# One-core gated attention and FFN kernel: a float32 first projection after matmuls on the identity, values kept first in DVE's last slot, another order at the end, and weights dequantised in tiles 3 to 6

### Which function is being tuned?

```python
def reference(x, ctx, g_xattn, g_ffn, Wq, bq, Wk, bk, Ws, bs_, weight_q, scales_and_zeros):
    # instance_norm and _layernorm both normalise over the last axis (512)
    q = _layernorm(x, axis=-1)
    qp = einsum('oc,bcn->bon', Wq, instance_norm(q)) + bq[None, :, None]
    kp = einsum('oc,bcm->bom', Wk, instance_norm(ctx)) + bk[None, :, None]
    sp = einsum('oc,bcm->bom', Ws, ctx) + bs_[None, :, None]
    attn = softmax(einsum('bcn,bcm->bnm', qp, kp), axis=-1)
    mean = einsum('bnm,bvm->bvn', attn, sp)
    mean_sq = einsum('bnm,bvm->bvn', attn, sp * sp)
    std = sqrt(relu(mean_sq - mean * mean))
    x = x + tanh(g_xattn[0]) * (instance_norm(ctx) * std + mean)
    w = (weight_q - 8.0) * scales + zeros          # by groups of 128 inputs
    return x + tanh(g_ffn[0]) * (_layernorm(x, axis=-1) @ w.T)
```

### What does the change do?

- PE multiplies the identity by itself 12 times before anything else, and then projects tile 0 with one float32 product for the queries and one for the keys, in place of three float32r products each. The hi and lo halves of tile 0's inputs are no longer made; the counts of their semaphores shift by one. DVE splits the projection weights after it has normalised both inputs.
- DVE keeps the values (`keep_values`) at the head of the extra work of slot 3 instead of at its end.
- The FFN weights are dequantised in tiles 3, 4, 5 and 6, one group of 128 inputs in each, instead of two in tile 6 and two in tile 7.
- At the end, DVE instead of POOL scales the context of tile 1, and does scaling, residual and statistics one tile after the other; PE transposes the first y in the midst of the last value product; ACT makes the first y and its hi half before later roots.

```diff
--- before.py
+++ after.py
@@ -34,6 +34,8 @@
     GROUPS = weight_q_t.shape[0] // P
     PAIRS = JC
     SBANKS = 4
+    WEIGHTS_AT = (3, 4, 5, 6)
+    WARM_UP = 12
     LAST = CHUNKS * TILES
     DMA = 16
     assert 2 * C == P and N == 512 and CHUNKS % SBANKS == 0
@@ -235,11 +237,17 @@
 
                 hi, lo, hi_done, lo_done, done = (
                     (x_hi, x_lo, x_hi_done, x_lo_done, q_done), (c_hi, c_lo, c_hi_done, c_lo_done, k_done))[which]
-                pe.wait_ge(hi_done, t + 1)
-                pe.wait_ge(lo_done, t + 1)
+                pe.wait_ge(hi_done, t)
+                pe.wait_ge(lo_done, t)
                 pe.matmul(into[:, :], w_qk_hi[:, which, :], hi[:, :], start=True, stop=False)
                 pe.matmul(into[:, :], w_qk_hi[:, which, :], lo[:, :], start=False, stop=False)
                 pe.matmul(into[:, :], w_qk_lo[:, which, :], hi[:, :], start=False, stop=True).then_inc(done, 1)
+
+            def project_whole(which, into):
+
+                whole, whole_done, done = ((xn[:, :], xn_done, q_done), (CTX[:, 0, :], ctxn_done, k_done))[which]
+                pe.wait_ge(whole_done, 1)
+                pe.matmul(into[:, :], w_qk[:, which, :], whole, start=True, stop=True).then_inc(done, 1)
 
             def scores(t, p):
 
@@ -295,12 +303,15 @@
                                      start=True, stop=True)
                 last.then_inc(s_done, 1)
 
-            pe.wait_ge(w_split, 1)
-            project(0, 0, proj_bank)
-            project(0, 1, pv_bank)
+            pe.wait_ge(ident_ready, 1)
+            for _ in range(WARM_UP):
+                pe.matmul(turn_bank[0][:, 0:P], ident[:, :], ident[:, :], start=True, stop=True)
+            pe.wait_ge(params_loaded, DMA)
+            project_whole(0, proj_bank)
+            project_whole(1, pv_bank)
             scores(0, 0)
             scores(0, 1)
-            pe.wait_ge(ident_ready, 1)
+            pe.wait_ge(w_split, 1)
 
             for t, p in slots:
                 if following(t, p, 2):
@@ -320,11 +331,6 @@
                     weigh(t - 1, p // 2, 2 * (p % 2) + 1)
                 if p == 2:
                     value_product(t)
-            for b in range(2):
-                for i in range(JC):
-                    weigh(TILES - 1, b, i)
-
-
             def turn_y(u):
                 pe.wait_ge(y_done, u + 1)
                 if u >= 2:
@@ -351,7 +357,11 @@
                 mm.then_inc(ffn_done, 1)
 
             pe.wait_ge(exp_done, LAST)
-            turn_y(0)
+            for b in range(2):
+                for i in range(JC):
+                    weigh(TILES - 1, b, i)
+                    if (b, i) == (1, 1):
+                        turn_y(0)
             turn_y(1)
             pe.wait_ge(ffn_hi_done, GROUPS)
             pe.wait_ge(ffn_lo_done, GROUPS)
@@ -405,10 +415,6 @@
             act.wait_ge(params_loaded, DMA)
             act.copy(w_qk_hi[:, :, :], w_qk).then_inc(w_hi_ready, 1)
             act.activation(tanh_g[:, :], gates, ACT.Tanh).then_inc(gates_ready, 1)
-            for part, whole, whole_done, part_done in ((x_hi, xn[:, :], xn_done, x_hi_done),
-                                                       (c_hi, CTX[:, 0, :], ctxn_done, c_hi_done)):
-                act.wait_ge(whole_done, 1)
-                act.copy(part[:, :], whole).then_inc(part_done, 1)
             keep_hi(0, 0, proj_bank)
             keep_hi(0, 1, pv_bank)
             exponential(0, 0, 0)
@@ -447,15 +453,15 @@
 
 
             root(1)
+            root(2)
             keep_sums(TILES - 2, 1)
-            root(2)
             root(3)
+            normalise_y(0)
+            keep_sums(TILES - 1, 0)
+            normalise_y(1)
+            keep_y_hi(0)
             root(4)
-            keep_sums(TILES - 1, 0)
-            normalise_y(0)
-            normalise_y(1)
             keep_sums(TILES - 1, 1)
-            keep_y_hi(0)
             keep_y_hi(1)
             normalise_y(2)
             root(5)
@@ -514,8 +520,9 @@
                 else:
                     dve.wait_ge(rstd_done, t + 1)
                 if which == 0:
+                    if t > 1:
+                        dve.wait_ge(x_lo_done, t - 1)
                     if t > 0:
-                        dve.wait_ge(x_lo_done, t)
                         dve.wait_ge(q_done, t)
                     dve.tensor_scalar(xn[:, :], X[:, t, :], mean_var[:, 0, 0:1], rstd[:, 0:1],
                                       ALU.subtract, ALU.mult).then_inc(xn_done, 1)
@@ -624,15 +631,10 @@
 
             statistics(0)
             normalise(0, 0)
+            normalise(0, 1)
             dve.wait_ge(w_hi_ready, 1)
             dve.tensor_tensor(w_qk_lo[:, :, :], w_qk, w_qk_hi[:, :, :].bitcast(F32),
                               ALU.subtract).then_inc(w_split, 1)
-            normalise(0, 1)
-            dve.wait_ge(x_hi_done, 1)
-            dve.tensor_tensor(x_lo[:, :], xn[:, :], x_hi[:, :].bitcast(F32), ALU.subtract).then_inc(x_lo_done, 1)
-            dve.wait_ge(c_hi_done, 1)
-            dve.tensor_tensor(c_lo[:, :], CTX[:, 0, :], c_hi[:, :].bitcast(F32),
-                              ALU.subtract).then_inc(c_lo_done, 1)
             keep_lo(0, 0, proj_bank)
             keep_lo(0, 1, pv_bank)
             statistics(1)
@@ -654,6 +656,9 @@
                         reciprocal(*following(t, p, 1), b)
                 if p < 2 and t + 1 < TILES:
                     keep_lo(t + 1, p, proj_bank)
+                if p == 3:
+                    keep_values(t, 0)
+                    keep_values(t, 1)
                 if t + 2 < TILES:
                     if p == 0:
                         statistics(t + 2)
@@ -661,12 +666,11 @@
                         normalise(t + 2, 0)
                     if p == 3:
                         normalise(t + 2, 1)
-                else:
-                    g = (t - TILES + 2) * (GROUPS // 2) + p // 2
-                    if p % 2 == 0:
-                        scale_weights(g)
-                    else:
-                        weights_hi(g)
+                if t in WEIGHTS_AT:
+                    if p == 1:
+                        scale_weights(WEIGHTS_AT.index(t))
+                    if p == 3:
+                        weights_hi(WEIGHTS_AT.index(t))
                 if t >= 2:
                     if p == 1:
                         with_mean(t - 2)
@@ -675,24 +679,19 @@
                         variance(t - 2)
                     if p == 3:
                         relu(t - 2)
-                if p == 3:
-                    keep_values(t, 0)
-                    keep_values(t, 1)
-
-            dve.wait_ge(root_done, 1)
-            dve.tensor_tensor(CTX[:, 0, :], CTX[:, 0, :], VAR[:, 0, :], ALU.mult).then_inc(scaled_done, 1)
-            after_attention(0)
-            row_statistics(0)
-            after_attention(1)
-            finish_statistics(0)
-            row_statistics(1)
-            finish_statistics(1)
+
+            for u in range(2):
+                dve.wait_ge(root_done, u + 1)
+                dve.tensor_tensor(CTX[:, u, :], CTX[:, u, :], VAR[:, u, :], ALU.mult).then_inc(scaled_done, 1)
+                after_attention(u)
+                row_statistics(u)
+                finish_statistics(u)
             with_mean(TILES - 2)
             square_mean(TILES - 2)
+            variance(TILES - 2)
+            relu(TILES - 2)
             after_attention(2)
-            variance(TILES - 2)
             row_statistics(2)
-            relu(TILES - 2)
             finish_statistics(2)
 
 
@@ -742,8 +741,9 @@
                 whole, hi, lo, hi_done, lo_done, used = (
                     (xn[:, :], x_hi, x_lo, x_hi_done, x_lo_done, q_done),
                     (CTX[:, t, :], c_hi, c_lo, c_hi_done, c_lo_done, k_done))[which]
-                pool.wait_ge(hi_done, t + 1)
-                pool.wait_ge(used, t)
+                pool.wait_ge(hi_done, t)
+                if t > 1:
+                    pool.wait_ge(used, t)
                 pool.tensor_tensor(lo[:, :], whole, hi[:, :].bitcast(F32), ALU.subtract).then_inc(lo_done, 1)
 
             def normalise_probs(t, p, b):
@@ -801,19 +801,18 @@
                         split_lo(t + 2, 0)
                     if p == 3:
                         split_lo(t + 2, 1)
-                else:
-                    g = (t - TILES + 2) * (GROUPS // 2) + p // 2
-                    if p % 2 == 0:
-                        dequantise(g)
-                    else:
-                        weights_lo(g)
+                if t in WEIGHTS_AT:
+                    if p == 2:
+                        dequantise(WEIGHTS_AT.index(t))
+                if t - 1 in WEIGHTS_AT and p == 0:
+                    weights_lo(WEIGHTS_AT.index(t - 1))
 
 
             def scale_context(u):
 
                 pool.wait_ge(root_done, u + 1)
-                if u == 1:
-                    pool.wait_ge(scaled_done, 1)
+                if u == 2:
+                    pool.wait_ge(scaled_done, 2)
```

(3 more changed lines are left out.)

### What does the profiler show before the change?

The page is one execution under the profiler, slowest core; times in us unless marked ns, Lnnn a source line. Parts: engine busy times, 40 slices in busy tenths (PEclk is TensorE's granted clock), DMA queues, the critical chain, the costliest instruction groups (busy, mean ns, idle before and its releaser), DMA issues.

```text
span 190.6 us, 2772 instructions
## 1 busy us (share of the span) xinstructions
PE 168.4 (88%) x816; PEld 106.4 (56%) x816; DVE 149.0 (78%) x336; ACT 125.0 (66%) x270; POOL 117.0 (61%) x143
## 2 busy tenths in 40 slices
PE   0367986999999999999999999999997985999993
PEld 0244763566556556655565565656455434776881
DVE  3669979847797888798788979797684889999741
ACT  2326796677778596778759696877779846534510
POOL 2206857727853674677287457869997775898200
PEclk9999999999999999999999999999999999999998
DMA  5935469202000100100020001001000000012312
GB/s 193 343 118 150 180 228 396 98 0 55 0 3 0 55 2 0 26 33 3 0 58 0 0 0 55 0 3 55 2 0 0 5 0 0 0 55 98 122 59 110
DMA packets 5870, 11.94 MB, mean 63 GB/s; under 512 B 608, under 2 KB 736, under 8 KB 5856
## 3 DMA queue, kind: packets, MB, share of 16 engines
q1 hardware_dynamic: 5856, 11.77, 18.1%
HBM read 9.67 MB, written 2.10 MB: 62 GB/s over the span
## 4 chain that ended last, share of the span: by engine, by line
PE 63%; DVE 21%; issue 5%; POOL 4%; ACT 2%; DMA 2%; SPq 0%; DVEq 0%; ACTq 0%
PE pv_bank L280 20%; PE score_bank L255 13%; PE turn_bank L267 11%; PE proj_bank L240 4%; PE proj_bank L294 3%; DVE neg_max L548 3%; PE score_bank L345 3%; PE score_bank L349 2%; PE score_bank L346 2%; DVE X L594 2%; DMA params_sb<-in_params 2%; PE proj_bank L242 2%; PE proj_bank L241 2%; DVE values L585 2%; DVE stats L600 2%
## 5 line engine op out<-in xcount | busy, mean ns | idle before, releaser
L753 POOL TENSOR_SCALAR probs<-probs,rden 128x512 f32<-128x512 f32 x64 | 49.5, 786 | 24.1 <-DVE rden L555 24.0
L280 PE MATMUL pv_bank<-probs_t,values 128*128 128x512 f32 x120 | 56.4, 594 | 0.5 <-ACT VAR L397 0.5
L548 DVE TENSOR_REDUCE neg_max<-score_bank 128x1 f32<-128x512 f32 x64 | 43.2, 680 | 14.3 <-PE score_bank L255 14.2
L381 ACT ACTIVATE probs<-score_bank,neg_max 128x512 f32<-128x512 f32 x64 | 43.9, 699 | 4.4 <-DVE neg_max L548 4.1
L388 ACT COPY probs_t<-turn_bank 128x512 f32<-128x512 f32 x64 | 34.4, 591 | 7.8 <-PE turn_bank L267 7.8
L267 PE MATMUL turn_bank<-ident,probs 128*128 128x128 f32 x256 | 35.0, 281 | 1.0 <-ACT probs_t L388 1.0
L267 PEld LDWEIGHTS turn_bank<-ident,probs 128*128 128x128 f32 x256 | 29.3, 143 | 9.7 <-issue 5.8
L280 PEld LDWEIGHTS pv_bank<-probs_t,values 128*128 128x128 f32 x120 | 20.7, 191 | 16.0 <-issue 16.0
L255 PE MATMUL score_bank<-k_hi,q_hi 64*128 64x512 f32 x64 | 17.0, 527 | 3.7 <-DVE k_lo L541 2.5
L255 PEld LDWEIGHTS score_bank<-k_hi,q_hi 64*128 64x128 f32 x64 | 6.5, 197 | 21.0 <-issue 19.4
L396 ACT COPY MEAN<-pv_bank 64x512 f32<-64x512 f32 x15 | 8.7, 579 | 13.8 <-PE pv_bank L280 13.8
(11 more groups left out here) (98 smaller groups left out, 290.8 us busy)
## 6 DMA issues: line engine op xcount, KB each, us to landing
X<-in_x SPq DMA_DIRECT2D x8, 256.0 KB, 2.8
CTX<-in_context SPq DMA_DIRECT2D x8, 256.0 KB, 3.0
ctx_now<-in_context SPq DMA_DIRECT2D x8, 256.0 KB, 2.6
sz<-in_scales_zeros SPq DMA_DIRECT2D x4, 512.0 KB, 7.8
out<-result SPq DMA_DIRECT2D x8, 256.0 KB, 2.0
w_int<-in_weight_q_t SPq DMA_DIRECT2D x1, 1024.0 KB, 5.4
params_sb<-in_params SPq DMA_DIRECT2D x1, 226.0 KB, 4.3
```

The costliest lines, as they stand in the source:

```text
L280: mm = pe.matmul(sums_bank(t, b)[:, :], values[t % 2][:, i, b, :, :].rearrange("p a c -> p (a c)"), probs_t[t % 2][b][:, i, :], start=(i = ...
L381: act.activation(probs[c % SBANKS][:, :], score_bank[c % SBANKS][:, :], ACT.Exp, bias=neg_max[:, c:c + 1], accum_out=den[:, c:c + 1]).then ...
L548: dve.tensor_reduce(neg_max[:, c:c + 1], score_bank[c % SBANKS][:, :], AX_X, ALU.max, negate=True).then_inc(max_done, 1)
L753: pool.tensor_scalar(probs[c % SBANKS][:, :], probs[c % SBANKS][:, :], rden[:, c:c + 1], 1.0, ALU.mult, ALU.mult).then_inc(probs_done, 1)
```

### What were the times without the change?

| | before |
|---|---|
| device time, median of 3 (lowest to highest) | 191.76 us (191.51 to 194.28) |
| the profiled execution: its own time / its span | 192.41 us / 190.6 us |
| PE busy | 168.4 us (88%) |
| DVE busy | 149.0 us (78%) |
| ACT busy | 125.0 us (66%) |
| POOL busy | 117.0 us (61%) |
| chain that ended last | PE 63%, DVE 21%, issue 5%, POOL 4% |

### What happened to the run time?

The kernel now needs 3.1% less time.

The changed kernel takes 186.87 us (median of 4 executions, 185.59 to 188.07), the kernel before 192.59 us in the same series: a ratio of 0.969, with a 95% interval from 0.963 to 0.976. It is 5.7 us faster. The profiled execution took 185.86 us, with a span of 184.1 us (190.6 before), so the two traces differ by 6.5 us. The changed kernel's four times stand in two groups, 185.6 and 185.9 against 187.9 and 188.1; what probably moves it so is told with the experiment on the order at the end.

What follows compares the result with a forecast made beforehand. From 30 to 140 us PE was taken to bound the kernel (15.85 of 16 us busy). The terms 3.6 + 1 + 4 + 1 = 9.6 us gave 182.2 us, with a range of 178.0 to 187.5.

Steps and rivals of the forecast that it cites:

- the weights: Tiles 3 to 6: dequantising the FFN weights there should fit with little loss; no us were set aside for it.
- the end: After the last weights: first y, first FFN product and DVE's work behind them come about 4 us earlier, reaching the end.
- the values: First tiles: keeping values first may remove part of a stall, counted as 1 us.
- The start: Before the first scores: keys' half near 8.0 us gains 2.9, six score products on a warm array 0.7; together 3.6 us.
- The rival in the forecast: Dequantisation in four tiles delays POOL's division, PE waits some 3 us in each, array cold again: 194 us; slower-by-over-2% chance 0.02.
- less crowding on POOL in tile 7: Tile 7: less crowding on POOL brings one further us.

Runs made afterwards that it cites:

- the experiment on the order at the end: The changed kernel with the old order at the end on PE, ACT, DVE and POOL, weights still in tiles 3 to 6: 186.44 us, ratio 0.967.

### Why the range held but the sum was too large

The forecast was 182.2 us, a gain of 9.6; the gain was 5.7 us by the medians and 6.5 in the traces. The direction was right, and the time lay inside the range of 178.0 to 187.5 us, near its upper end. The sum behind it was half as large again as the gain in the traces: two terms, the weights and the end, were too good by 2 us each, and one, the values, was too small by 1.3 us. That the one made up for part of the others was luck: with the values at the 1 us forecast for them, the time would have been about 188.2 us by this sum, outside the range.

**What made the kernel faster** was, in the two traces, three things of similar size: an earlier start (3.2 us), the values kept first (about 2.3 us) and a shorter end (3.0 us). One part of the same change took 2.0 us back: the weights' work in tiles 3 to 6. The 3.2 us hold where the clock's slow stretch falls early, as in the trace; in other executions less of them is left.

**The start** was put at 3.6 us, from an earlier hi half of the keys (2.9) and faster scores (0.7). The first value product came 3.22 us earlier, and with the old start put back alone it came 2.99 us later again, at an unchanged spacing behind it. The mechanism and nearly the size were right. The keys' hi half gained 2.61 of its 2.9 us, and the scores and what follows them 0.61 of 0.7; the chain of waits there runs mostly through DVE. Without the identity matmuls the first scores began at 11.48 us, with them at 9.93 and with the old start at 12.39, so 1.55 us of it is the faster array and 0.9 us the single product. The rows show the two rates: the float32 product of the queries, two instructions, takes 2.05 us without the identity matmuls and 1.10 with them. The Trainium skill, "TensorE: Matmul & The Clock Gate", in its part on the clock gate, says that an idle array stands at 1.2 GHz and that activity releases it to 2.4; the rows agree. The gain is not the same in every execution. Some have a stretch at half clock at 24 us, and with it the second value product started at 41.05 us in place of 39.49, against 42.50 with the old start: 1.45 us of the 3.0 are left. By the medians the old start cost 1.9 us.

**The values** were given 1 us, "part of a stall in the first tiles". That was too little: PE's wait of 1.8 us fell to 0.2, and later tiles became shorter too: four of the gaps between value products fell from 17.12 us to 16.93 where the weights do not stand in the way. With the values put last alone, the one such gap without weights was 17.14 us again. In sum the values brought 1.58 us between the first and the second value product (17.10 to 15.52; with the old start, where neither trace has a slow stretch there, 17.10 to 15.54), and 0.74 between the second and the eighth (100.54 us before, against 99.80 with the weights back in tiles 6 and 7). With the values put last the kernel took 189.95 us against 186.87, and PE waited 4.7 us for them in four places.

**The weights in tiles 3 to 6** were the step that failed: "dequantisation should fit in tiles 3 to 6 with little loss", read from busy shares (DVE 13.46 and POOL 9.81 of 16 us). It cost 2.02 us. The sum of work does fit: with the lo half of each group made one slot later on POOL, the same work in the same tiles cost nothing (99.79 us from the second to the eighth value product, against 99.80 with no weights there and 101.82 in the changed kernel), and the kernel took 184.66 us. What cost was the place. In slot 0 POOL has the inverse deviation (0.70 us) to make, and with the lo half (1.28 us) behind it the two divisions that PE waits for began at 86.06 us and not at 84.65. Begun so late, they ran beside three DVE instructions with two operands in SBUF, the scaling of weights, the mean and its square, and took 2.75 us instead of 1.36. The Trainium skill, "SBUF — State Buffer", on who interferes with whom, says that a DVE instruction with two SBUF inputs contends with a GpSimd instruction that reads SBUF, over a shared pair of ports that it calls an exclusive lock; the rows agree with it, while no run took that contact away by itself. The rival in the forecast named this cause rightly, but priced it at 3 us a tile; it was 0.8 us in one tile and 1.25 in the next (17.72 and 18.18 us against 16.93), and none where the next tile had no inverse deviation to make (tile 6, 16.92 us).

**The end** was put at 4 us, and 1 us more for less crowding on POOL in tile 7. It gave 2.98 us (45.77 us from the eighth value product to the end before, 42.79 after). The cause was read rightly. Before, POOL scaled the second context at 152.05 us, 7.2 us after the eighth value product had started, and DVE waited 1.67 us for it. With the weights gone and the old order kept, POOL did so 4.4 us after (147.26), and the end took 43.28 us: 2.5 of the 3.0 us, with the clock at 1.00 in both traces. The new order adds 0.5. These 2.5 us are not the weights' alone, since the values kept first come in as well: before, POOL had stood idle 1.21 us for them with the last weights and the context behind. With the weights put back into tiles 6 and 7 alone, 2.74 us went away, but 1.3 of these are a stretch at half clock, so the shares of weights and order stay open where they overlap. The size was wrong at two places. First, DVE became the limit sooner than counted: from its first scaling to the first `yt_lo` its list took 11.0 us with hardly a gap (143.73 to 154.70), and one step in it swelled. From that `yt_lo` on both kernels took the same 29.4 us to the end (161.25 to 190.6 and 154.70 to 184.1), so what was gained before it did reach the end, as forecast. The timelines of DVE and POOL:

```profile
151.41 1.52 DVE L585 TENSOR_SCALAR VAR<-VAR 128x512 f32<-128x512 f32 x1
```

```profile
151.38 1.26 POOL L816 TENSOR_TENSOR CTX<-CTX,VAR 128x512 f32<-128x512 f32 x1
```

That maximum with zero takes 0.73 us at 143.08, beside POOL's work on the values, and took 0.40 us in the kernel before at 160.59, with POOL idle. Second, the crowding: POOL's last two divisions did become shorter (1.79 us against 2.31 before), but PE's wait there stayed at 1.04 us, because ACT ended it, with a table load and a root ahead of the copy that PE needs:

```profile
140.87 1.28 ACT L412 ACT_TABLE_LOAD   x1
142.16 0.63 ACT L412 ACTIVATE VAR<-VAR 128x512 f32<-128x512 f32 x1
142.70 1.05 ACT L398 COPY probs_t<-turn_bank 128x512 f32<-128x512 f32 x2
```

So this 1 us was off the path and brought nothing. The terms as measured are 3.2 + 2.3 - 2.0 + 3.0 = 6.5 us, in place of 3.6 + 1 + 0 + 5 = 9.6.

What stays open: where the slow stretch of the clock falls costs 1.56 us between two traces of the same instructions, and this is probably what spreads the times of one kernel (185.6 to 188.1 us), but the slower executions of the changed kernel were not traced, and what places the stretch was not tried.

### What carries over to other kernels?

Work moved into "free" time of an in-order engine must be checked slot by slot: what stands in the queue behind it, who waits for that, and which instruction of another engine it will now run beside. A busy share of 61% said that it fits; one slot decided between 2 us lost and none. When one engine's load leaves the end, look which engine takes over there before counting the whole interval as gained, and try each part of a bundled change alone: here moving the weights lost in the middle (2.0 us) about what it brought at the end, and with one instruction in another slot the middle lost nothing and the kernel took 184.66 us, at a ratio to the kernel before of 0.956 in place of 0.969.

### What did the runs show of the hardware?

- POOL's two divisions of 128x512 take 1.36 us in all, and 2.75 us beside three DVE instructions with two SBUF operands each. DVE's maximum with zero took 1.52 us while POOL's multiplication ran beside it, and 0.40 us with POOL idle.
- The granted clock shows 1.00 from the start of every trace, yet in the kernel before float32r products of 512 columns stand 0.43 us apart (8.54, 8.97 and 9.40 us) until some 21 us, which is 1.2 GHz, and 0.23 us later. It shows a fall to 0.50 only once the array has been fast; so at the start the rate must be read from the spacing of the products.
- The array fell back to 0.50 of the clock after pauses of 1.80 to 2.15 us, at 16 us in one execution and at 24 us in another of the same instructions; without the identity matmuls it fell back as well. Not every such pause was followed by a fall: one of 2.14 us before 13.69 us was not (the changed kernel with the old end order), nor PE's wait of 1.8 us for the values in the kernel before.
